# Each gather waits for the gather two ahead of it, on semaphores of their own

**Trace summary.** One profiled execution on the slowest core, in us unless ns is written; L12 is line 12 of the kernel. 1 busy time (PEld: TensorE's weight loads), 2 busy tenths in 40 slices (PEclk: granted clock), 3 DMA queues, 4 the chain that ended last, 5 costly groups with the idle time before them and its releaser, 6 DMA issues.

```text
span 129.3 us, 3519 instructions
## 1 busy us (share of the span) xinstructions
PE 106.5 (82%) x1516; PEld 87.6 (68%) x1516; DVE 71.3 (55%) x105; ACT 63.9 (49%) x103; POOL 63.9 (49%) x70
## 2 busy tenths in 40 slices
PE   5966999999999999997633988998389997263993
PEld 5944767777778677685523777987389986243991
DVE  5657999999999999995000723811072201054101
ACT  3059458999999999984411230350206243201020
POOL 2777877777878787777778777750000000000000
PEclk9995589999999999999995558999977999859599
DMA  3881473855746599311212122120000000000000
GB/s 97 240 217 46 113 238 114 228 148 183 202 84 202 165 265 313 86 49 52 63 43 66 46 66 58 48 61 5 5 0 5 0 0 0 5 5 5 0 0 0
DMA packets 5541, 11.39 MB, mean 88 GB/s; under 512 B 1994, under 2 KB 2510, under 8 KB 5526
## 3 DMA queue, kind: packets, MB, share of 16 engines
q1 hardware_dynamic: 3334, 6.92, 18.3%
q0 software_dynamic: 2048, 4.20, 12.5%
q10 hardware_dynamic: 144, 0.05, 0.2%
HBM read 11.16 MB, written 0.00 MB: 86 GB/s over the span
## 4 chain that ended last, share of the span: by engine, by line
PE 75%; issue 12%; DVE 7%; ACT 4%; POOL 0%; DVEq 0%; ACTq 0%
PE ring L464 28%; PE gps L490 11%; PE ring L512 10%; PE ring L475 6%; PE ring L521 6%; PE gps L435 4%; PE gps L449 4%; DVE onehot L357 4%; PE ring L507 4%; PE ring L497 2%; PE ring L528 1%; ACT far L261 1%; DVE lo L365 1%; ACT hi L247 1%; DVE gram L374 1%
## 5 line engine op out<-in xcount | busy, mean ns | idle before, releaser
L230 POOL DMA_INDIRECT rows<-tbl,ids_sb x64 | 63.3, 989 | 21.5 <-issue 19.2
L357 DVE TENSOR_SCALAR onehot<-gps,row_f 125x512 fp32r<-125x512 f32 x60 | 40.6, 748 | 2.6 <-PE gps L449 2.6
L464 PE MATMUL ring<-onehot,hi 125*128 125x512 f32 x80 | 24.6, 433 | 3.2 <-ACT hi L242 2.5
L490 PE MATMUL gps<-emb 128*32 128x27 f32 x1024 | 14.2, 210 | 12.8 <-issue 11.9
L490 PEld LDWEIGHTS gps<-emb 128*32 128x32 f32 x1024 | 12.5, 127 | 15.0 <-issue 13.5
L464 PE MATMUL ring<-onehot,lo 125*128 125x512 f32 x80 | 22.6, 407 | 0.0
L464 PEld LDWEIGHTS ring<-onehot,hi 125*128 125x128 f32 x80 | 15.0, 202 | 10.1 <-DVE onehot L357 4.8
L374 DVE COPY gram<-gps 128x432 f32<-128x432 f32 x4 | 3.6, 894 | 28.3 <-PE gps L490 28.3
L464 PEld LDWEIGHTS ring<-onehot,lo 125*128 125x128 f32 x80 | 16.0, 200 | 3.6
L512 PE MATMUL ring<-zt,w1z 117*128 117x128 f32 x96 | 15.5, 304 | 0.4 <-ACT zt L305 0.4
L261 ACT ACTIVATE far<-gps,neg_row 125x512 f32<-125x512 f32 x20 | 12.5, 674 | 5.3 <-PE gps L449 5.3
(11 more groups left out here) (35 smaller groups left out, 84.0 us busy)
## 6 DMA issues: line engine op xcount, KB each, us to landing
raw<-tbl SPq DMA_DIRECT2D x9, 448.0 KB
rows<-tbl,ids_sb POOLq DMA_INDIRECT x64, 2.6
w1z<-w SPq DMA_DIRECT2D x1, 702.0 KB
w_sb<-w SPq DMA_DIRECT2D x1, 512.0 KB
raw<-tbl SPq DMA_DIRECT2D x9, 52.0 KB
raw<-tbl SPq DMA_DIRECT2D x2, 224.0 KB
bot<-bottom_t SPq DMA_DIRECT2D x1, 256.0 KB, 4.0
w1b<-w SPq DMA_DIRECT2D x1, 256.0 KB
```

The lines of the kernel that those rows point to most:

```text
L230: nc.gpsimd.indirect_dma_start(out=rows[:, t % ROW_RING, slot - 1, :], out_offset=None, in_=tables[table], in_offset=bass.IndirectOffsetOn ...
L357: ins = nc.vector.tensor_scalar(onehot[:, n % OH_RING, k, :], gps[0:KP, t % 2, :], row_f[:, c:c + 1], None, ALU.is_equal)
L464: mm = nc.tensor.matmul(ring[:, b, :], part_of[:, t % HL_RING, c * D:(c + 1) * D], onehot[:, n % OH_RING, k, :], start=(c == 0 and part_of ...
L490: mm = nc.tensor.matmul(gps[QP * q:QP * q + QP, t % 2 * UNITS + part, k * NF:(k + 1) * NF], one, one[:, 0:NF], start=True, stop=True)
```

**Starting point.**

| what | before |
|---|---|
| time, median of 3 runs (lowest to highest) | 131.08 us (130.26 to 131.37) |
| time of the profiled execution | 131.03 us |
| its span | 129.3 us |
| PE busy | 106.5 us (82%) |
| DVE busy | 71.3 us (55%) |
| ACT busy | 63.9 us (49%) |
| POOL busy | 63.9 us (49%) |
| gathers: count, first and last start | 64, at 3.7 and 85.3 us |
| transposes of the turns: first and last start | 22.0 and 107.8 us |
| mean granted clock of PE | 0.894 |
| mean busy share of DMA engines: table loads and weights, gathers | 18.3%, 12.5% |

**Reference program.**

```python
# ids: 512 x 26; tables: 1000 to 125000 rows of 128 floats
e = jnp.stack([tbl_0[ids[:, 0]], ..., tbl_25[ids[:, 25]]], axis=1)
all_emb = jnp.concatenate([bottom_output[:, None, :], e], axis=1)    # 512 x 27 x 128
gram = jnp.einsum('bfd,bgd->bfg', all_emb, all_emb)
z = gram[:, _TRIU_I, _TRIU_J]                                        # 351 pairs
h = jnp.concatenate([z, r_bottom_output], axis=1)                    # 479
h = jnp.maximum(h @ W_top1 + b_top1, 0.0)                            # 512
h = jnp.maximum(h @ W_top2 + b_top2, 0.0)                            # 256
y = h @ W_top3
```

**Change tried.** One constant is new, `IN_FLIGHT = 2`. Each gather gets a semaphore of its own, 64 in place of 16. Ahead of each gather but the first two, POOL waits for the semaphore of the gather issued two before it, across tiles too. Ahead of a turn, PE waits for the semaphores of its four gathers in turn, where it waited for one that all four raised.

```diff
@@ -48,6 +48,7 @@
+IN_FLIGHT = 2
@@ -144,7 +145,7 @@
-        rows_in = [[sem(f"rows_in{t}_{g}") for g in range(TURNS)] for t in range(TILES)]
+        rows_in = [[sem(f"rows_in{t}_{n}") for n in range(NG)] for t in range(TILES)]
@@ -225,12 +226,16 @@
                     for slot in slots:
+                        before = NG * t + slot - 1 - IN_FLIGHT
+                        if before >= 0:
+
+                            pool.wait_ge(rows_in[before // NG][before % NG], 16)
                         table = GATHERED[slot - 1]
                         col = t * TABLES + table
                         nc.gpsimd.indirect_dma_start(
                             out=rows[:, t % ROW_RING, slot - 1, :], out_offset=None, in_=tables[table],
                             in_offset=bass.IndirectOffsetOnAxis(ap=ids_sb[:, col:col + 1], axis=0),
-                        ).then_inc(rows_in[t][g], 16)
+                        ).then_inc(rows_in[t][slot - 1], 16)
@@ -469,7 +474,8 @@
                 elif step == "turn":
                     wait_emptied(step, t, part)
                     slots = GROUPS[part]
-                    pe.wait_ge(rows_in[t][part], 16 * len(slots))
+                    for slot in slots:
+                        pe.wait_ge(rows_in[t][slot - 1], 16)
```

**Forecast.** PE, working in order without waits from 18 to 57 us, was taken to set the time; gathers falling behind its turns add a delay of 2 to 3 us that reaches the end: 131.1 + 2.1 = 133.2 us, range 130.5 to 137.0.

**Effect.** The edit cost 11.1% of the run time.

| | before | with the change |
|---|---|---|
| median of 10 runs | 130.86 us | 145.93 us |
| lowest to highest | 129.74 to 131.86 us | 144.17 to 152.45 us |
| profiled execution (span) | 131.03 us (129.3) | 146.58 us (144.8) |
| ratio, 95% interval | | 1.1106 [1.1047, 1.1165] |

The change makes the kernel 11% slower, outside the range of the prediction. The profiled execution is 0.65 us above the median, so its trace stands for the kernel.

A forecast was written before the change was run, and what follows sets the result against it.

The forecast's parts named there:

- the last turns stay free: End of the kernel: the last turns, 20 us behind their gathers, would not be delayed by the waits.
- PE sets the time: Looks, 18 to 57 us: PE goes through its order of work without a wait worth naming.
- the gathers' lead over the turns would be used up in the looks: Looks: the lead holds only at 1.24 us a gather; number 31 lands at 59.7 us against a turn at 56.85.
- the delay would reach the end: Behind the looks: PE works in order and the tail is a chain, so 2 to 3 us of delay reach the end.
- quiet stretches pace at 1.3 to 1.4 us: POOL's gathers without table loads: two take 2.5 us plus waking of 0.1 to 0.3 us; the pace was 1.25 us.
- the pace among table loads: POOL's gathers while tables load: 1.65 to 1.75 us each, from a mean landing of 3.2 us.
- estimated mean landing of 3.2 us: Gathers among table loads: put between the median of 2.8 us and the 5.7 us around 41 to 46 us.
- median of 2.8 us: Gathers from 17 to 62 us, before the change: median time from issue to landing, against 2.5 us in a quiet stretch.
- the prediction's rule, half of landing and wake-up: Gathers two in flight: two take one landing plus the waking of POOL, estimated at 0.1 to 0.3 us.
- the prediction's strongest way to no change: Looks: fewer gathers land at 2.5 to 3.0 us in loads, pace 1.5 us, time 131.1 us; within 1% has chance 0.37.
- the change takes away no work: Whole change: no work is removed, only a wait added; gather n can't start before n-2 has landed.

**Why the prediction was wrong.**

**The main cause.** POOL's wait for the gather two ahead makes the gathers too slow for the looks, since each pair waits for a landing that the loads of tables and weights stretch from 2.5 to mostly 4.3 to 6.2 us. With the waits on the first 36 gathers alone the kernel took 141.3 us, with those on the last 28 alone 122.7, and with none but the new semaphores 123.8, against 145.9 for the whole change and 130.9 before. By the ratios the waits cost 145.93 - 0.9531 x 130.86 = 21.2 us, and 6.1 us are given back by another part of the same change. The prediction said that the last turns stay free. The waits on the last 28 cost nothing alone, but behind late looks they do: with the whole change the last turn of all waits 3.56 us for its gather, and with the waits on the first 36 alone it waits for none.

**Right: what bounds the looks, and where the wait would bite.** The prediction said that PE sets the time, that the gathers' lead over the turns would be used up in the looks and that the delay would reach the end. PE waited 11.1 us for gathers at the turns of the looks, and the last of them started at 77.6 us in place of 61.9. It also said that quiet stretches pace at 1.3 to 1.4 us; they did, at 1.37 us, with 0.26 us from a landing to POOL's next start.

**Wrong: the pace among table loads, the term of the sum that was mis-sized.** It was put at 1.65 to 1.75 us from an estimated mean landing of 3.2 us, and was 2.35 us. Two errors made that. First, the estimate of landings was too low: the "median of 2.8 us" between 17 and 62 us mixed a quiet end into it, and the trace of before gave a landing for only 32 of the 64 gathers, since four shared a semaphore; 20 of those before 46 us had a mean of 3.8 us, and with the change gathers 4 to 21 had 4.15. By the prediction's rule, half of landing and wake-up, that makes 2.2 us. Second, half of the mean landing is not the pace. Gathers leave in pairs, and a pair costs the longer of its landings, 4.3 to 6.2 us in most links of the chain that ended last, plus 0.26 us. A look with its turn takes 4.95 us and needs two pairs. At 2.35 us each up to gather 23 and 1.37 us behind it, gather 35, the last that the looks need, starts at 74.9 us, where the prediction had it land at 65.3.

**Wrong: that few gathers in flight would land sooner, the prediction's strongest way to no change.** Landings stayed at 2.6 to 5.7 us between 21 and 42 us, 4.2 in the median, where with the new semaphores and no wait on POOL the median was 3.5. They follow what else is loaded: with seven of the ten table loads left out and the waits kept, the median landing was 2.5 us and the cost of the waits fell from 21.2 to 11.2 us (135.7 us, against 124.5 without waits). The Trainium skill says in "DMA: Bandwidth & Descriptors", section "SWDGE vs HWDGE vs iDMA", that a DMA engine takes turns between its queues, those fed by POOL and those fed by the other engines. The trace agrees in so far as a gather gets through while tables load, but with all ten loads beside it the median landing was 4.2 us, against 2.5 with three.

**Missed: PE's longer wait list pays back 6 us.** The prediction said that the change takes away no work and gave the three more waits of PE ahead of each turn no price. The kernel before with three waits more on PE ahead of each turn, all on semaphores raised at the start, took 123.8 us, 0.9505 times before; the new semaphores without any wait on POOL took 123.8 us too. PE's idle time in the grams that ends for nothing the profile shows fell from 11.9 to 7.6 and 6.4 us. Before, breaks stood in the first gram after 88 matmuls and 127 more; they now stand after 83 and 127, and the one at 83 shows no idle time. With 127 weight loads the 127 matmuls make 254 instructions. The Trainium skill, in "Runtime: NRT & Kernel Launch", section "Instruction fetch mechanics", says that an engine's instructions are refilled in blocks of 256, which fits that spacing. It also says that the refill is mostly hidden; in these grams it isn't. The trace has a packet of 16,384 bytes on a queue for instructions at each break, and PE goes on 1.2 to 1.6 us after it has landed, for up to 2.5 us of idle time.

Whether the first break costs anything goes by the packet's start. Before, it came at 64.10 us, behind the start of the gram at 63.24, and PE stood for 2.42 us. With three more waits it came at 60.56 us, was in 1.2 us ahead of the gram, and PE didn't stop. Where PE had waited for a gather at the last turn of the looks the packet was late again: with the whole change it came at 78.56 us, the gram at 78.20, and PE stood for 1.74 us. That the added waits move the breaks and bring the gain is shown, and so is the packet at each break. Why the packet starts earlier is not: it would be so if it were asked for at a place in PE's stream that now lies ahead of the wait in front of the gram. The stream didn't grow by one instruction for each wait either, as 27 waits stand ahead of the first gram and its break moved by 5 matmuls with their weight loads, 10 instructions.

**Clock.** Behind the 5.4 us wait PE ran at 0.50 of its clock from 42 to 48 us. The prediction had no term for it. It didn't set the 16 us in the looks, since the chain goes through gathers alone there, but some of the last 2.2 us of the loss stand in a tail with a clock of 0.76, against 0.90 without the waits.

**What to carry to other kernels.**

A limit on transfers in flight is priced by the longest landings while other data are loaded, not by the quiet landing and not by half a mean: compare the longer landing of each group in flight with the time in which the consumer eats that group. Where several transfers raise one semaphore, a trace can show the landing of only some of them (32 of 64 here), so look how many a median is made of. And before a small gain or loss is put down to the idea of a change, run its side effects alone: here three waits on PE that never stop it were worth 5%.

**What was not expected of the hardware.**

- Three waits more ahead of each of 16 turns, all met long before, made the kernel 5% faster (131.7 to 123.8 us in the medians), with less idle time of PE among 1024 small matmuls and a clock of 1.00 in place of 0.67 and 0.50 in the stretch from 66 to 78 us.
- Each idle stretch of PE inside those small matmuls stands at a packet of 16,384 bytes on a queue for instructions; the packet takes 0.9 to 1.4 us, and PE goes on 1.2 to 1.6 us after it.
- A gather of 64 KB that lands in 2.5 us alone took up to 8.3 us while tables or weights were loaded (9.3 us with the semaphores alone), though POOL was busy with it for 0.94 us as ever.
- In the changed kernel six gathers between 80 and 104 us landed in 3.0 to 3.5 us though no table or weights were loaded. During each of the six, one of the instruction packets was moved (at 81.9, 85.4, 89.1, 92.8, 100.1 and 104.1 us), and the others in that stretch whose landing the trace tells took 2.5 or 2.6 us.
